# Second cross-attention: values as the stationary side of mixing, engine programs ordered by whole batches

### Which function is being tuned?

```python
x = x + _L0_xattn_ref(_layernorm(x), ctx_1024, ...)
x = x + _L0_attn_ref(_layernorm(x), ...)
x = x + _L0_ffn_ref(_layernorm(x), ...)
x = x + _L1_xattn_ref(_layernorm(x), ctx_1024, ctx_1024, ..., 3)   # x: 128 x 32 x 128, ctx_1024: 128 x 257 x 128
x = x + _L1_attn_ref(_layernorm(x), ...)
x = x + _L1_ffn_ref(_layernorm(x), ...)

def _L1_xattn_ref(x, h_a, h_t, ...):        # DIM = 128, NH = 8, HD = 16
    q_a, q_t = heads(lin(x, W_qa, b_qa)), heads(lin(x, W_qt, b_qt))
    k_a, v_a = heads(lin(h_a, W_ka, b_ka)), heads(lin(h_a, W_va, b_va))
    k_t, v_t = heads(lin(h_t, W_kt, b_kt)), heads(lin(h_t, W_vt, b_vt))
    q_a, q_t = rope(q_a, cos_m, sin_m), rope(q_t, cos_m, sin_m)
    k_a, k_t = rope(k_a, cos_a, sin_a), rope(k_t, cos_t, sin_t)
    ratio_g = jax.nn.sigmoid(gating_factor[e])
    s_a = jnp.einsum('bhtd,bhkd->bhtk', q_a, k_a)
    s_t = jnp.einsum('bhtd,bhkd->bhtk', q_t, k_t) * ratio_g
    w = jax.nn.softmax(jnp.concatenate([s_a, s_t], axis=-1) / np.sqrt(HD), axis=-1)
    out = jnp.einsum('bhtk,bhkd->bhtd', w, jnp.concatenate([v_a, v_t], axis=2))
    out = lin(out.transpose(0, 2, 1, 3).reshape(B, T, C), W_o, b_o)
    ...
```

### What does the change do?

Within the second cross-attention:

- In mixing, and in the mixing of the last context row, the values are stationary (64 columns) and the turned probabilities move (128 columns). The result lies with head dimensions on partitions, one half of the heads in each half of the partitions. Mixing runs once per batch, for both units, and not once per unit.
- The output's normalization changes with it: the inverse sums are spread over the head dimensions (ScalarE), turned by TensorE into spare columns of the score banks, copied out (ScalarE), multiplied with the mixed values (VectorE), and the four heads of a half are summed by two additions on VectorE. Before it was one multiplication on VectorE and a gather on TensorE.
- All engine programs run by batch. TensorE scores both units first; VectorE makes both rotations between the two maxima; the weighing and summing of gathered rows stand behind one another after the second batch's values.
- The widening of the t queries and the spreading of the last values move from GpSimd to ScalarE.

The diff, cut to its core:

```diff
+
+        SPARE = M + 3
+
+        def ahead(t, s, b, nxt):
+
+            if b + 1 < BT:
+                return t, s, b + 1
+            return (t + 1, 1 - s, 0) if nxt else None
 
...
-            def mix(t, s, u):
-                b, p = divmod(u, 2)
-                pe.wait_ge(S["pT"].sem, S["pT"].upto(t, u + 1))
+            def mix(t, s, b):
+                pe.wait_ge(S["pT"].sem, S["pT"].upto(t, 2 * b + 2))
                 pe.wait_ge(S["v"].sem, S["v"].upto(t, b + 1))
-                if u == 0:
+                if b == 0:
                     if S["masked"].given(t - 1):
                         pe.wait_ge(S["masked"].sem, S["masked"].upto(t - 1))
                 for g in range(2):
-                    at = p * GW
                     for c in range(MC):
-                        mm = pe.matmul(ps_o[:, b, at:at + GW], pT[:, u % 2, g, c, :],
-                                       v[:, b % 2, c, g * D + at:g * D + at + GW],
-                                       start=(u == 0 and g == 0 and c == 0), stop=False, skip_group_check=True)
+                        for p in range(G):
+                            mine = slice(p * GW, (p + 1) * GW)
+                            mm = pe.matmul(ps_o[mine, b, :], v[:, b % 2, c, g * D + p * GW:g * D + (p + 1) * GW],
+                                           pT[:, p, g, c, :], start=(b == 0 and g == 0 and c == 0), stop=False,
+                                           skip_group_check=True)
                 mm.then_inc(S["mixed"].sem, 1)
...
             def mix_last(t, s):
                 pe.wait_ge(S["vl"].sem, S["vl"].upto(t))
                 pe.wait_ge(S["plT"].sem, S["plT"].upto(t))
-                for p in range(G):
-                    at = slice(p * GW, (p + 1) * GW)
-                    mm = pe.matmul(ps_o[:, :, at], plT[:, p, :], vl[:, s, :, at], start=False, stop=True,
-                                   skip_group_check=True)
+                for b in range(BT):
+                    for p in range(G):
+                        mine = slice(p * GW, (p + 1) * GW)
+                        mm = pe.matmul(ps_o[mine, b, :], vl[:, s, b, mine], plT[:, p, :], start=False, stop=True,
+                                       skip_group_check=True)
                 mm.then_inc(S["mixed_all"].sem, 1)
...
 
-                pe.wait_ge(S["masked"].sem, S["masked"].upto(t))
+                pe.wait_ge(S["spread"].sem, S["spread"].upto(t))
+                if S["shares"].given(t - 1):
+                    pe.wait_ge(S["shares"].sem, S["shares"].upto(t - 1))
                 for b in range(BT):
-                    mm = pe.matmul(ps_y[:, b * N:(b + 1) * N], om[:, b, :, :], pick, start=True, stop=True)
+                    mm = pe.matmul(ps_s[:, b, SPARE:SPARE + P], om[:, b, :, :], ident, start=True, stop=True)
                 mm.then_inc(S["o_made"].sem, 1)
...
             def tile(t, s, prev=True, nxt=True):
                 n = 1 - s
-                scores(t, s, 0)
-                scores(t, s, 1)
-                pe.wait_ge(S["v"].sem, S["v"].upto(t, 1))
-                if prev:
-                    if S["with_bias"].given(t - 2):
-                        pe.wait_ge(S["with_bias"].sem, S["with_bias"].upto(t - 2))
-                keys_a(t, s, 1)
-                if prev:
-                    mix(t - 1, n, UN - 2)
-                    turn(t - 1, n, UN - 1)
-                keys_t(t, s, 1)
...
+                for b in range(BT):
+                    one = ahead(t, s, b, nxt)
+                    if b == 1 and prev:
+                        pe.wait_ge(S["shares"].sem, S["shares"].upto(t - 1))
+                    scores(t, s, 2 * b)
+                    scores(t, s, 2 * b + 1)
+                    if one:
+                        pe.wait_ge(S["v"].sem, S["v"].upto(t, b + 1))
+                        if b == 0 and S["with_bias"].given(t - 2):
+                            pe.wait_ge(S["with_bias"].sem, S["with_bias"].upto(t - 2))
+                        if b == 2 and nxt:
+                            pe.wait_ge(S["vl_biased"].sem, S["vl_biased"].upto(t + 1))
+                        if b == 3:
+                            pe.wait_ge(S["q_parts"].sem, S["q_parts"].upto(t + 1))
+                        keys_a(*one)
+                    if b:
+                        turn(t, s, 2 * b - 1)
+                    elif prev:
+                        turn(t - 1, n, UN - 1)
+                    if one:
+                        keys_t(*one)
+                    if b:
+                        mix(t, s, b - 1)
+                    elif prev:
+                        mix(t - 1, n, BT - 1)
+                        turn_last(t - 1, n)
+                    if b == 1 and nxt:
+                        pe.wait_ge(S["kt_parts"].sem, S["kt_parts"].upto(t, 3))
+                        turn_x(t + 1)
+                    if b == 2 and nxt:
+                        pe.wait_ge(S["kt_parts"].sem, S["kt_parts"].upto(t, 4))
+                        own_q(t + 1)
+                    if one:
+                        values(*one)
+                    if b == 0 and prev:
+                        pe.wait_ge(S["exped"].sem, S["exped"].upto(t, 2))
+                        gather(t - 1)
+                        mix_last(t - 1, n)
+                    if b == 1 and nxt:
+                        pe.wait_ge(S["xT"].sem, S["xT"].upto(t + 1))
+                        ctx_wait(pe, t + 1, n)
+                        last_values(t + 1, n)
+                    if b == 3 and prev:
+                        project(t - 1)
+                    turn(t, s, 2 * b)
...
-            def keep_oT(t):
+            def spread(t):
+                act.wait_ge(S["maskinv"].sem, S["maskinv"].upto(t))
+                if S["o_made"].given(t - 1):
+                    act.wait_ge(S["o_made"].sem, S["o_made"].upto(t - 1))
+                act.activation(om[:, :, :, :].rearrange("p b h d -> p (b h) d"),
+                               bc(maskinv[:, :, :, :].rearrange("p b g h -> p (b g h)").unsqueeze(2), (P, BT * H, HD)),
+                               ACT.Copy).then_inc(S["spread"].sem, 1)
+
+            def keep_shares(t):
                 act.wait_ge(S["o_made"].sem, S["o_made"].upto(t))
-                act.activation(oT[:, :], ps_y[:, 0:P], ACT.Copy).then_inc(S["oT"].sem, 1)
+                if S["masked"].given(t - 1):
+                    act.wait_ge(S["masked"].sem, S["masked"].upto(t - 1))
+                act.activation(shares[:, :, :], ps_s[:, :, SPARE:SPARE + P], ACT.Copy).then_inc(S["shares"].sem, 1)
...
             def tile(t, s, prev=True, nxt=True):
...
+                for b in range(BT):
+                    if b == 0 and prev:
+                        spread(t - 1)
+                    if b:
+                        keep_pT(t, s, 2 * b - 1)
+                    elif prev:
+                        keep_pT(t - 1, n, UN - 1)
+                    exp(t, s, 2 * b)
+                    exp(t, s, 2 * b + 1)
+                    if b == 0 and prev:
+                        keep_last(t - 1)
+                    if b == 0 and nxt:
+                        norm_x(t + 1)
+                    if b == 1 and nxt:
+                        keep_xT(t + 1)
+                    if b == 2 and nxt:
+                        spread_last_values(t + 1, n)
+                    if b == 3 and nxt:
+                        widen_t(t + 1, n)
+                    if nxt:
+                        round_ctx(t + 1, n, b)
+                    if b == 0 and prev:
+                        keep_shares(t - 1)
+                    keep_pT(t, s, 2 * b)
...
-            def output(t, s):
+            def invert(t, s):
                 dve.wait_ge(S["exped"].sem, S["exped"].upto(t))
                 dve.reciprocal(inv[:, :, :], den[:, s, :, :]).then_inc(S["inv"].sem, 1)
                 dve.wait_ge(S["inv"].sem, S["inv"].upto(t))
+                if S["spread"].given(t - 1):
+                    dve.wait_ge(S["spread"].sem, S["spread"].upto(t - 1))
                 dve.tensor_tensor(maskinv[:, :, :, :], bc(inv[:, :, :].unsqueeze(3), (P, BT, G, HG)),
                                   bc(quad[:, 0:HG].unsqueeze(1).unsqueeze(1), (P, BT, G, HG)), ALU.mult)\
                     .then_inc(S["maskinv"].sem, 1)
-                dve.wait_ge(S["maskinv"].sem, S["maskinv"].upto(t))
+
+            def own_heads(t):
                 dve.wait_ge(S["mixed_all"].sem, S["mixed_all"].upto(t))
-                if S["o_made"].given(t - 1):
-                    dve.wait_ge(S["o_made"].sem, S["o_made"].upto(t - 1))
-                dve.tensor_tensor(om[:, :, :, :].rearrange("p b h d -> p (b h) d"),
-                                  ps_o[:, :, :].rearrange("p b (k d) -> p (b k) d", d=HD),
-                                  bc(maskinv[:, :, :, :].rearrange("p b g h -> p (b g h)").unsqueeze(2),
-                                     (P, BT * H, HD)), ALU.mult).then_inc(S["masked"].sem, 1)
+                dve.wait_ge(S["shares"].sem, S["shares"].upto(t))
```

(184 more changed lines are left out.)

27 lines of the change are left out of this document (2 added, 25 removed).

### What does the profiler show before the change?

The page is one execution under the profiler, slowest core; times in us unless marked ns, Lnnn a source line. Parts: engine busy times, 40 slices in busy tenths (PEclk is TensorE's granted clock), DMA queues, the critical chain, the costliest instruction groups (busy, mean ns, idle before and its releaser), DMA issues. The chain is left out here.

```text
span 3267.7 us, 85764 instructions
## 1 busy us (share of the span) xinstructions
PE 2659.8 (81%) x28352; PEld 2173.0 (67%) x28352; DVE 2150.7 (66%) x5966; ACT 1595.0 (49%) x4701; POOL 1628.3 (50%) x2714
## 2 busy tenths in 40 slices
PE   7999999996766139977999999999996776677596
PEld 4666666665555039976888888888885665565474
DVE  5777777775898426655677776777765555676444
ACT  5666666665565013332444444444444555666243
POOL 3555555553677730017777777777752221222442
PEclk9999999999888569988999999999998898888798
DMA  2000000000111536641111111111100002000124
GB/s 94 27 19 26 19 26 19 26 20 2 41 51 49 201 106 177 173 141 34 32 35 30 36 36 30 36 36 30 36 20 1 2 0 85 15 15 19 44 60 112
DMA packets 156941, 160.16 MB, mean 49 GB/s; under 512 B 22704, under 2 KB 135728, under 8 KB 155952
## 3 DMA queue, kind: packets, MB, share of 16 engines
q1 hardware_dynamic: 85376, 79.95, 8.6%
q0 software_dynamic: 20736, 42.64, 4.4%
q10 hardware_dynamic: 50608, 34.75, 3.4%
HBM read 103.56 MB, written 53.69 MB: 48 GB/s over the span
## 5 line engine op out<-in xcount | busy, mean ns | idle before, releaser
L1944 POOL DMA_INDIRECT y_picked<-f_ys,idy x256 | 246.2, 962 | 309.4 <-POOLq L98 267.0
L1811 ACT ACTIVATE y_prob<-y_ps_s,y_mx 128x514 f32<-128x514 f32 x256 | 176.5, 689 | 410.2 <-DVE y_mx L2019 410.2
L2332 POOL DMA_INDIRECT f_xs<-acc,f_idx x256 | 265.3, 1036 | 130.5 <-issue 80.7
L1096 ACT ACTIVATE x_prob<-x_ps_s,x_mx 128x289 f32<-128x289 f32 x512 | 253.0, 502 | 98.0 <-DVE x_mx L1339 97.4
L1625 PE MATMUL y_ps_o<-y_v,y_pT 128*128 128x64 f32 x2048 | 262.2, 273 | 10.9 <-DVE y_om L2112 9.0
L1625 PEld LDWEIGHTS y_ps_o<-y_v,y_pT 128*128 128x128 f32 x2048 | 246.9, 191 | 29.2 <-ACT y_pT L1819 28.8
L1339 DVE TENSOR_REDUCE x_mx<-x_ps_s 128x2 f32<-128x578 f32 x256 | 192.9, 754 | 56.8 <-PE x_ps_s L899 56.7
L1819 ACT ACTIVATE y_pT<-y_ps_t 128x512 f32<-128x512 f32 x256 | 152.9, 597 | 149.2 <-PE y_ps_t L1611 146.1
L1894 POOL TENSOR_TENSOR y_ka<-y_ka,y_ka_sin 128x257 f32<-128x257 f32 x128 | 139.1, 1087 | 141.3 <-DVE y_ka_sin L2029 138.2
L1346 DVE COPY x_pT<-x_ps_t 128x512 f32<-128x512 f32 x256 | 175.3, 685 | 46.6 <-PE x_ps_t L913 46.5
L2019 DVE TENSOR_REDUCE y_mx<-y_ps_s 128x1 f32<-128x514 f32 x256 | 176.0, 688 | 27.3 <-PE y_ps_s L1597 25.4
(11 more groups left out here) (496 smaller groups left out, 8449.2 us busy)
## 6 DMA issues: line engine op xcount, KB each, us to landing
fe_xg<-f_xs SPq DMA_DIRECT2D x320, 64.0 KB, 2.2
f_ys<-fe_yk ACTq DMA_DIRECT2D x160, 128.0 KB, 2.4
x_ctxT<-ctx_dram SPq DMA_DIRECT2D x32, 514.0 KB, 3.6
y_ctxT<-ctx_dram SPq DMA_DIRECT2D x32, 514.0 KB, 3.6
f_weights<-w_one_dram ACTq DMA_DIRECT2D x1, 10240.0 KB, 29.6
ge_xg<-g_xs SPq DMA_DIRECT2D x72, 66.0 KB, 1.9
f_xs<-acc,f_idx POOLq DMA_INDIRECT x256
y_picked<-f_ys,idy POOLq DMA_INDIRECT x256
```

The costliest lines, as they stand in the source:

```text
L1096: ins = act.activation(prob[:, p, g, :], ps_s[:, gg, 0:KEYS], ACT.Exp, bias=mx[:, p, g:g + 1], accum_out=den[:, s, b, gg:gg + 1])
L1811: ins = act.activation(prob[:, p, :, :], ps_s[:, 2 * p:2 * p + 2, 0:M], ACT.Exp, bias=mx[:, p:p + 1], accum_out=den[:, s, b, p:p + 1])
L1944: pool.indirect_dma_start(out=picked[:, t % 2, k * D:(k + 1) * D], out_offset=None, in_=ys, in_offset=bass.IndirectOffsetOnAxis(ap=idy[:, ...
L2332: pool.indirect_dma_start(out=self.xs, out_offset=bass.IndirectOffsetOnAxis(ap=self.idx[:, t, k:k + 1], axis=0), in_=row, in_offset=None). ...
```

### What were the times without the change?

| | |
|---|---|
| median of 3 runs | 3265.24 us (3263.58 to 3268.47) |
| profiled execution: time, span | 3269.46 us, 3267.7 us |
| PE busy | 2659.8 us (81%) |
| DVE busy | 2150.7 us (66%) |
| ACT busy | 1595.0 us (49%) |
| POOL busy | 1628.3 us (50%) |
| granted TensorE clock, mean of the span | 0.92 |
| y mixing, L1625, PE (x2048) | 262.2 us busy, mean 273 ns |
| y mixing, L1625, PEld (x2048) | 246.9 us busy, mean 191 ns |
| y maximum, L2019, DVE (x256) | 176.0 us busy, mean 688 ns |

### What was predicted before the run?

The prediction took a chain through shared PSUM banks to bound the stage, counted on VectorE: 22.2 + 0.75 + 4.4 + 1.2 + 0.95 + 2.3 = 31.8 us per tile, 0.6 more, times 32 20 us: 3285 us, range 3215 to 3320.

### What happened to the run time?

Slower: a run takes 2.7% more time than it did.

The kernel became slower: 3353.45 us (3349.53 to 3358.1) after against 3265.92 us (3263.58 to 3268.47, the kernel before timed beside it), a ratio of 1.0268 with a 95% interval of 1.025 to 1.0287. That is 87.5 us more; the forecast was 20 us more, 3285 us with a range up to 3320 us.

The account below looks back on a forecast made before the run.

Parts of the forecast that it names:

- New mixing costs 60 to 65 ns per record, so 4 us per tile of TensorE work go: Second cross-attention's mixing: 64-column stationaries cut 128 ns per record to 60 to 65, TensorE's busy time 29.7 to 25.7 us.
- A hole of 1.3 us behind each key product, which one turn can't fill: Last key matmul to next weight load: one 0.4 us turn fills it, TensorE idles 0.9 us per batch, VectorE waits 1.1.
- VectorE's busy time grows to 22.95 us per tile: VectorE in the changed stage: 22.2 us busy per tile plus 0.75 us for the two new additions.
- VectorE's idle time adds 8.85 us: VectorE's waits per tile: 4.4 us in four holes, 1.2 for values, 0.95 for own queries first, 2.3 in first batch.
- The waits for the t keys and for the values: VectorE per tile: 4.4 us in four holes; 1.2 us for values and 0.95 while own queries go ahead of them.
- a wait in the first batch: VectorE in each tile's first batch: about 2.3 us, where the gather waits for the second exponential.
- The sum: VectorE's busy and idle time per tile: 31.8 us, 0.6 more than before, times 32 tiles 20 us.
- If TensorE stays the limit, 3138 us: Rival: waits don't line up, TensorE keeps 1.5 us idle per tile, tile 27.2 us; chance of any faster result 0.32.

Follow-up runs that it names:

- the repaired kernel: Changed kernel with VectorE's side work, the t queries' widening, the last values' spreading and the last mixing moved back, new mixing kept: 3261.94 us, ratio 0.9979 to before.

### Why the direction was right and the size was not

The main cause, shown from both sides: the second cross-attention isn't limited by TensorE's throughput but by a chain through two shared PSUM banks (a keys, rotation, t keys, rotation, values, their copy), and the change took 3.8 us per tile of TensorE work out of that chain's holes, where it was worth little, and put other engines' side work onto the chain. Halving the mixing of the old kernel, 4.1 us per tile or 131 us in all, gave 25 us, though TensorE was busy 95% of the stage; some 25 us more were hidden by a lower granted clock (0.97 and not 1.00), which still leaves most of the 131 without effect. Moving VectorE's weighing, adding, widening and rotation of the own queries out of the holes of the old kernel, alone, cost 57 us. In the changed kernel, moving VectorE's side work back gave 39 us, moving the widening of the t queries and the spreading of the last values back to GpSimd 36 us, and moving the last mixing back between the key products 17 us. Together that is 91.5 us (3353.45 to 3261.94), the whole loss of 87.5 us and a little more, with the new mixing kept. The tile is then as long as before the change, 31.25 and 31.18 us.

Step by step:

- "New mixing costs 60 to 65 ns per record, so 4 us per tile of TensorE work go": nearly right. It measured 68 ns (76.6 us for 1120 records) and 3.8 us per tile. The Trainium skill, "TensorEngine Tiling (Array Packing)", section "When to Use Tiling", names this very exchange, swapping the stationary and the streaming side where the streaming side has 64 columns or fewer, with two column tiles; the trace agrees that the matmuls get cheaper, 128 to 68 ns. TensorE's busy time fell by only 2.0 us per tile (29.7 to 0.813 x 34.09 = 27.7), where 4 were forecast. The new gather, 1.2 us and not 1.0, explains little of the difference; the rest was not followed.
- "A hole of 1.3 us behind each key product, which one turn can't fill": right for VectorE, whose wait for the t keys came to 75.4 us in 600 us, 4.28 us per tile, against 4.4 forecast; it was 5.4 us in 600 before. For TensorE it was too large: 0.9 us of idle time were forecast in each batch, and 0.59 us were measured (41.0 us in 70 waits), in part because the 1.3 us were counted from the start of the last key matmul. This size isn't in the sum.
- "VectorE's busy time grows to 22.95 us per tile": right, 0.667 x 34.09 = 22.7.
- "VectorE's idle time adds 8.85 us": this is the term that failed; it measured 11.3 us. The waits for the t keys and for the values were in the sum (4.28 and 1.6 us measured, 4.4 and 2.15 forecast), and so was a wait in the first batch (1.2 us measured for the last mixing, 2.3 forecast). VectorE's wait for the a keys, 48.8 us in 600 us or 2.8 per tile, and its wait for the first scores, 19.1 us or 1.1 per tile, were not. Neither was new: in the kernel before they were 44.2 and 14.6 us in 600, 2.3 and 0.8 us per tile, and the forecast left them out without a reason. The forecast saw that VectorE's block of weighing and sum (1.2 and 1.9 us) delays VectorE itself. It didn't follow TensorE's a keys, which wait for the last values' bias behind that block (TensorE idle 1.51 us in each tile) and so start late as well, nor ScalarE's widening behind the last exponential (1.03 us in each tile).
- The sum: 0.6 us per tile was forecast, 2.9 us measured (31.2 to 34.09). 2.9 x 32 is 93 us, where 87.5 were timed. VectorE's busy time and its idle time are all of a tile, so the whole error lies in the idle term.
- "If TensorE stays the limit, 3138 us": no sign of it. The run with half of the mixing left out, which asks just this, gave 25 us of 131, and some 42 by estimate at full clock. The Trainium skill, "Perfetto Trace Analysis", section "Identifying the Most-Contended Engine", says that the matmul busy share isn't a good measure of how close TensorE is to its limit, and these runs agree. The same section advises to optimize the most occupied engine first; here TensorE was that engine in the stage, busy 95% with matmuls and 82% with weight loads, and taking 3.8 us per tile from it went with a slower kernel.

At full clock the mixing's time counted for about a third in either order: in the old order 4.1 us less per tile gave 1.3 us, and in the changed order the old direction, 3.8 us more, cost 1.2 us. The run with the old direction in the changed kernel took 88 us more, but some 42 of them came with a granted clock of 0.96 and not 1.00. What stays open is what set that clock, and what the 31.2 us of a tile are made of in the repaired kernel. It still has TensorE idle for 1.5 us in the stretch behind the fourth batch's a keys, where VectorE sums the rows; the row sum was not tried at another place.

### What carries over to other kernels?

Where several products take turns in the same PSUM banks, draw up the chain of product and read, and mark its holes on each engine; work that stands in a hole costs little, and taking it away gives little: here a third of its time. When such work is shortened or merged, side work of every engine has to be moved into the holes that open, and out of the stretches where the next product waits: here three such moves, of VectorE's, ScalarE's and TensorE's side work, were worth 39, 36 and 17 us. For each operation that is moved, follow its semaphore to the other engine that waits for it, not only its own engine's queue: a 0.27 us bias behind a 1.9 us sum was the last thing that TensorE's next keys waited for. And compare the granted clock before a difference between two kernels is put down to the work: 0.96 against 1.00 was about half of one difference here, 42 of 88 us.

### What did the hardware show?

Two matmuls with 64 stationary columns each, into the two halves of the partitions and issued in turn, cost 68 ns per record with 128 columns moving; with 128 stationary columns and 64 moving it was 128 ns.

With half of the mixing left out the granted clock was 0.97 in a stage where TensorE was busy 88% of the time; in the changed kernel it was 1.00 at 81%. The 0.97 is the mean of full clock and of short falls: in about every other tile the clock was 0.52 for 3.5 us, behind waits of TensorE of 1.12 and 0.58 us, and the batch took 9.01 us and not 7.56. Other tiles had the same two waits at full clock. In the changed kernel with the old direction of mixing such a fall made the third batch 12.45 us long and not 8.34. What decides between a tile with a fall and one without was not looked into.
